# A four-layer graph network on one core: ten engine walks written out without loops, and five smaller edits

### What is the reference?

```python
x = _layernorm(x + gcn(x))                    # neighbour sums, x @ W, layer norm, relu
x = _layernorm(x + conv_layers(x))            # three attention layers, 2 heads of 128
x = _layernorm(x + sage(x))                   # mean of neighbours, two products, batch norm
x = _layernorm(x + angle(x, edge_attr_128))   # attention, 8 heads of 16, gate, layer norm

# one attention layer (conv); angle has the same softmax over the edges of a target
alpha = (q[tgt] * (k[src] + e)).sum(-1) / sqrt(HEAD_DIM)
a = exp(alpha - segment_max(alpha, tgt)[tgt])
msg = (v[src] + e) * a / segment_sum(a, tgt)[tgt]
h = elu(segment_sum(msg, tgt).mean(heads) + x @ Wskip + bskip)
x = _layer_norm(x + h, ln_g, ln_b)

# batch norm, at the end of sage
out = (out - mean) * rsqrt(var + 1e-5) * gamma + beta

# the end of angle, x being its input
beta = sigmoid(concat([out, x_r, out - x_r]) @ Wbeta)
out = beta * x_r + (1 - beta) * out
out = (out - mu) / sqrt(var + 1e-5) * ln_gamma + ln_beta
return x + relu(out)            # and the outer line adds x once more: x + (x + relu(...))
```

### What does the change do?

- `walk` is called with `cut` 1 in conv and in angle, on every engine: no loop is left there, and all seven turns are written out with constant wait values. Sage, batch_norm and the setup keep theirs.
- In the first conv layer the seven loads of `beta` (the `ln_b` row of the last layer) go out behind the first record loads and count on a semaphore of their own; GpSimd waits for them ahead of its first use of `beta`, and no longer ahead of its walk.
- At the end of sage the root of the batch norm's variance is taken by ScalarE (`Ln`, then `Exp`) with one Newton step on VectorE, in place of a `pow` of one row of 128 elements on GpSimd.
- In angle the input is no longer doubled by ScalarE. The affine row is halved instead, at the start, and the second norm takes a quarter of the epsilon.
- In angle the seven `bn_stats` of the first norm alternate with the seven mixing instructions, and `sums` comes two columns earlier.
- In gcn the store of the running sums is asked for two chunks later in SyncE's walk.

```diff
@@ gcn
-              [], prep=True, sp_stages=[(3, keep)], begin=begin, sp_end=kept,
+              [], prep=True, sp_stages=[(1, keep)], begin=begin, sp_end=kept,
@@ conv
-            w_loads += [(beta[:, j, :], k.a["L1_gnn_ln_b"][k.L - 1].partition_broadcast(P)) for j in range(J)]
+            beta_in = sem("beta_in")
...
                 def one(t, u):
+                    if shift and u == 1 - EAHEAD:
+                        for j in range(J):
+                            sp.dma_start(beta[:, j, :], k.a["L1_gnn_ln_b"][k.L - 1].partition_broadcast(P)).then_inc(beta_in, 16)
...
-                walk(k, sp, one, EAHEAD, STORE)
+                walk(k, sp, one, EAHEAD, STORE, 1)
...
                         if shift and j == 6:
+                            if isinstance(t, int) and t == 0 and u == 0:
+                                pool.wait_ge(beta_in, 16 * J)
                             pool.dma_start(rows(k.res)[:, c.n, :], flat(beta), accum_op=ALU.add).then_inc(shifted, 16)
...
-                if shift:
-                    pool.wait_ge(w_in, 16 * len(w_loads))
-                walk(k, pool, one, 0, -ADD if last else 0)
+                walk(k, pool, one, 0, -ADD if last else 0, 1)
...
-                walk(k, dve, one, SCORE + 1, 5 if last else 3)
+                walk(k, dve, one, SCORE + 1, 5 if last else 3, 1)
@@ sage
-                pool.wait_ge(asked, 1)
-                pool.tensor_tensor(row[:, 2, :], row[:, 2, :], k.root[0:1, :].to_broadcast([1, D]), ALU.pow).then_inc(rooted, 1)
...
+                act.wait_ge(asked, 1)
+                act.activation(row[:, 3, :], row[:, 2, :], ACT.Ln).then_inc(rooting, 1)
+                act.wait_ge(rooting, 1)
+                act.activation(row[:, 3, :], row[:, 3, :], ACT.Exp, scale=-0.5).then_inc(rooted, 1)
...
-                step(dve.tensor_tensor(sh[:, 0:D], f(2), gb[:, 0, :], ALU.mult))
+                step(dve.tensor_tensor(f(4), f(3), f(3), ALU.mult))
+                step(dve.tensor_tensor(f(4), f(4), f(2), ALU.mult))
+                step(dve.tensor_scalar(f(4), f(4), -0.5, 1.5, ALU.mult, ALU.add))
+                step(dve.tensor_tensor(f(3), f(3), f(4), ALU.mult))
+                step(dve.tensor_tensor(sh[:, 0:D], f(3), gb[:, 0, :], ALU.mult))
@@ angle
-        first, second = PieceNorm(k, c, 0), PieceNorm(k, c, 1)
+        first, second = PieceNorm(k, c, 0), PieceNorm(k, c, 1, halved=True)
...
-                walk(k, pool, one, AHEAD, 6)
+                walk(k, pool, one, AHEAD, 6, 1)
...
-                        if j == 2 and c2.there:
-                            i = c2.slot(UB)
-                            wait(act, turned, c2.count(J, J))
-                            act.activation(own[:, i], own[:, i], ACT.Copy, scale=2.0).then_inc(doubled, 1)
...
+                begin(dve.tensor_scalar(k.ln_g[:], k.ln_g[:], 0.5, None, ALU.mult))
+                begin(dve.tensor_scalar(k.ln_b[:], k.ln_b[:], 0.5, None, ALU.mult))
...
-                    for i in range(J):
-                        ins = dve.scalar_tensor_tensor(...)
-                    ins.then_inc(mixed, 1)
+                    mixed_at = [None] * J
+                    for i in range(J + 1):
+                        if i < J:
+                            ins = dve.scalar_tensor_tensor(...)
+                            if i < J - 1:
+                                mixed_at[i] = order.put(ins)
+                            else:
+                                ins.then_inc(mixed, 1)
+                        if i > 0:
+                            if i < J:
+                                order.land(mixed_at[i - 1])
+                            else:
+                                dve.wait_ge(mixed, c.count(1, 1))
+                            ins = dve.bn_stats(out=first.raw[:, i - 1, :], in_=v[:, i - 1, :])
+                    first.taken = order.put(ins)
...
-                        if c2.there:
-                            if j == 2:
-                                first.stats(dve, order, y[:, c2.slot(2)])
-                            if j == 3:
-                                first.sums(dve, order, c2)
+                        if c2.there and j == 0:
+                            first.sums(dve, order, c2)
...
-                walk(k, dve, one, SCORE, 5)
+                walk(k, dve, one, SCORE, 5, 1)
```

More of the change, by code:

```diff
@@ L435, in _ @@
                 pool.memset(k.root[:], -0.5).then_inc(pooled, 1)
-                pool.memset(k.eps[:], PieceNorm.LN_SCALE * EPS).then_inc(pooled, 1)
+                pool.memset(k.eps[:, 0:1], PieceNorm.LN_SCALE * EPS).then_inc(pooled, 1)
+                pool.memset(k.eps[:, 1:2], PieceNorm.LN_SCALE * EPS / 4).then_inc(pooled, 1)
                 pool.memset(upper[:], 1.0).then_inc(pooled, 1)
                 pool.memset(lower[:], 1.0).then_inc(pooled, 1)
-                pool.wait_ge(pooled, 7)
+                pool.wait_ge(pooled, 8)
                 pool.iota(slot_i[:], pattern=[[1, COLS]], base=0, channel_multiplier=COLS).then_inc(consts, 1)
@@ L773, with __init__ @@
     LIFT = 1.5 * 2.0 ** (1.0 / 3.0)
-    def __init__(self, k, c, i):
+    def __init__(self, k, c, i, halved=False):
         sb = lambda n, s, d=F32: c.enter_context(k.nc.sbuf_tensor(k.name(n), s, d))
         self.k = k
+        self.eps, self.lift = (EPS / 4, k.eps[:, 1:2]) if halved else (EPS, k.eps[:, 0:1])
         self.raw = sb(f"raw{i}", [P, JN, 6])
@@ L803, in log @@
         act.wait_ge(self.radicand, c.count(1, 1))
-        act.activation(self.guess[:, i], self.mv[:, i, :, 1], ACT.Ln, bias=self.k.eps[:, 0:1], scale=self.LN_SCALE).then_inc(self.logged, 1)
+        act.activation(self.guess[:, i], self.mv[:, i, :, 1], ACT.Ln, bias=self.lift, scale=self.LN_SCALE).then_inc(self.logged, 1)
         act.wait_ge(self.logged, c.count(1, 1))
@@ L817, in root @@
         if n == 1:
-            self.at = order.put(dve.scalar_tensor_tensor(t, self.mv[:, i, :, 1], EPS, t, ALU.add, ALU.mult))
+            self.at = order.put(dve.scalar_tensor_tensor(t, self.mv[:, i, :, 1], self.eps, t, ALU.add, ALU.mult))
         elif n == 2:
@@ L1105, with __init__ @@
 class RowNorm:
-    def __init__(self, k, c, i):
+    def __init__(self, k, c, i, halved=False):
         sb = lambda n, s: c.enter_context(k.nc.sbuf_tensor(k.name(n), s, F32))
         self.k = k
+        self.eps = EPS / 4 if halved else EPS
         self.raw, self.mv = sb(f"row_raw{i}", [P, 6]), sb(f"row_mv{i}", [P, 2])
@@ L1116, in run @@
         step(dve.bn_aggr(out=self.mv[:], in_=self.raw[:]))
-        step(dve.tensor_scalar(self.mv[:, 1:2], self.mv[:, 1:2], EPS, None, ALU.add))
+        step(dve.tensor_scalar(self.mv[:, 1:2], self.mv[:, 1:2], self.eps, None, ALU.add))
         dve.nop().then_inc(self.asked, 1)
@@ L1919, in _ @@
                 pe.wait_ge(w_in, 16 * len(w_loads))
-                walk(k, pe, one, SCORE + 1, 1)
+                walk(k, pe, one, SCORE + 1, 1, 1)
             @b.scalar
@@ L1983, in one @@
                             norm2.log(act, c5)
-                walk(k, act, one, SCORE + 1, 6 if last else 3)
+                walk(k, act, one, SCORE + 1, 6 if last else 3, 1)
             @b.vector
@@ L2328, in sage @@
             sem(x) for x in ("turned1", "copied1", "made1", "asked1", "rooted1", "ready1", "put")]
-        counted1, ready, spread, asked, rooted = [sem(x) for x in ("counted1", "ready", "spread", "asked", "rooted")]
+        counted1, ready, spread, asked, rooting, rooted = [sem(x) for x in ("counted1", "ready", "spread", "asked", "rooting", "rooted")]
         p_j, p_t, p_z, p_c = n.p_t[0][0], n.p_t[1][0], n.p_m[0], n.p_m[1]
@@ L2620, in angle @@
         in_order = [sem(f"in_order{i}") for i in range(2)]
-        gate_in, gate_out, gated, part_in, doubled, mixed, resid = [
-            sem(x) for x in ("gate_in", "gate_out", "gated", "part_in", "doubled", "mixed", "resid")]
+        gate_in, gate_out, gated, part_in, mixed, resid = [
+            sem(x) for x in ("gate_in", "gate_out", "gated", "part_in", "mixed", "resid")]
         recf = rec[:].bitcast(F32)
@@ L2661, in _ @@
                     sp.dma_start(tile, ap).then_inc(w_in, 16)
-                walk(k, sp, one, EAHEAD, 4)
+                walk(k, sp, one, EAHEAD, 4, 1)
                 for u in range(UB):
@@ L2726, in _ @@
                 pe.wait_ge(w_in, 16 * len(w_loads))
-                walk(k, pe, one, SCORE + 1, 0)
+                walk(k, pe, one, SCORE + 1, 0, 1)
             @b.scalar
@@ L2786, in one @@
                                 ins.then_inc(part_in, 1)
-                walk(k, act, one, SCORE + 1, 5)
+                walk(k, act, one, SCORE + 1, 5, 1)
             @b.vector
@@ L2863, in mix @@
                     dve.wait_ge(gated, c.count(1, 1))
-                    for i in range(J):
-                        ins = dve.scalar_tensor_tensor(heads(v[:, i, :], W), heads(value_of(c.slot(UB), i), V)[:, :, 0:W], g[:, 2, i : i + 1],
-                                                       heads(v[:, i, :], W), ALU.mult, ALU.add)
```

(15 more changed lines are left out.)

### What does the profiler show before the change?

The page is one execution under the profiler, slowest core; times in us unless marked ns, Lnnn a source line. Parts: engine busy times, 40 slices in busy tenths (PEclk is TensorE's granted clock), DMA queues, the critical chain, the costliest instruction groups (busy, mean ns, idle before and its releaser), DMA issues. The chain is left out here.

```text
span 6850.3 us, 128866 instructions
## 1 busy us (share of the span) xinstructions
PE 4894.0 (71%) x27083; PEld 3641.8 (53%) x27083; DVE 5672.4 (83%) x28701; ACT 4764.6 (70%) x13748; POOL 4200.1 (61%) x4100
## 2 busy tenths in 40 slices
PE   4133233334999969999959888867996669888881
PEld 1022222223777757777746666645654547666661
DVE  9856778774999978999959999985775868999996
ACT  0006778873989967998949888983554647888884
POOL 7757777745666626555445555516774445777774
PEclk8555555556999989999979999988998989999995
DMA  3349996544777745555536666645664863444441
GB/s 102 98 100 153 169 171 135 126 115 121 215 208 219 215 133 162 182 183 179 172 114 171 176 175 174 174 129 159 206 205 167 294 234 131 149 147 149 139 149 42
DMA packets 645445, 1102.70 MB, mean 161 GB/s; under 512 B 268429, under 2 KB 403416, under 8 KB 644690
## 3 DMA queue, kind: packets, MB, share of 16 engines
q1 hardware_dynamic: 507730, 816.19, 38.7%
q0 software_dynamic: 137088, 280.47, 17.3%
HBM read 578.27 MB, written 544.97 MB: 164 GB/s over the span
## 5 line engine op out<-in xcount | busy, mean ns | idle before, releaser
L1857 POOL DMA_INDIRECT xs<-tab,rec x1176 | 1211.8, 1030 | 684.7 <-issue 298.9
L1948 ACT ACTIVATE z<-p_a 128x512 f32<-128x512 f32 x1176 | 696.4, 592 | 269.5 <-PE p_a L1788 263.3
L1942 ACT ACTIVATE st<-xs,cb 128x128 f32<-128x128 f32 x2352 | 808.4, 396 | 0.7 <-DVE cg L1579 0.7
L1893 PE MATMUL p_a<-w_all,xt 128*128 128x256 f32 x2352 | 737.8, 396 | 33.5 <-ACT xt L1933 30.2
L1896 PE MATMUL p_y<-w_all,xt 128*128 128x258 f32 x2352 | 728.1, 391 | 35.5 <-DVE cA L2013 34.8
L2048 DVE SCALAR_TENSOR_TENSOR st<-st,cg 128x128 f32<-128x128 f32 x2352 | 710.1, 341 | 9.5 <-ACT st L1942 7.3
L1014 PE MATMUL p_m<-b_rows,ones_bf 3*128 3x512 bf16 x224 | 100.2, 447 | 693.4 <-ACT z L1057 693.4
L2013 DVE CUSTOM_DVE_ANT_0 junk<-p_y,xs 128x129 f32<-128x129 f32 x2352 | 578.0, 281 | 17.8 <-PE p_y L1896 17.2
L1792 PE MATMUL p_m<-w_all,z 128*128 128x128 f32 x2352 | 582.6, 330 | 0.0
L1933 ACT ACTIVATE xt<-p_t 128x256 f32<-128x256 f32 (+1 forms) x1221 | 442.9, 363 | 152.6 <-PE p_t L1881 128.8
L2681 POOL DMA_INDIRECT xs<-res,rec x392 | 430.6, 1098 | 192.7 <-issue 89.9
(11 more groups left out here) (756 smaller groups left out, 16598.6 us busy)
## 6 DMA issues: line engine op xcount, KB each, us to landing
states<-st SPq DMA_DIRECT2D x168, 910.0 KB
own<-tab SPq DMA_DIRECT2D x168, 448.0 KB
tab<-o SPq DMA_DIRECT2D x168, 448.0 KB
runs<-run SPq DMA_DIRECT2D x112, 448.0 KB
tab<-out SPq DMA_DIRECT2D x112, 448.0 KB
x<-tab SPq DMA_DIRECT2D x112, 448.0 KB, 4.4
xd<-tab SPq DMA_DIRECT2D x168, 192.0 KB
angles<-st SPq DMA_DIRECT2D x56, 532.0 KB, 3.1
```

Of the source, the lines that this page charges most:

```text
L1857: pool.indirect_dma_start(xs[:, i, j, 0:D], None, table, bass.IndirectOffsetOnAxis(ap=rec[:, i, SRC, j : j + 1], axis=0)).then_inc(got_in[ ...
L1893: ins = pe.matmul(p_a[two(own_c, own_i)][:, 2 * D : 4 * D], xt[:, two(c, i), D : 2 * D], k.w_own[:], start=True, stop=True)
L1942: ins = act.activation(state_of(r, j)[:, h, :], xs[:, c.slot(UB), j, 0:D], ACT.Copy, scale=co.b[:, c.slot(2), h, j : j + 1])
L1948: act.activation(z[:, c.slot(RING), j, :], p_a[two(c, j)][:], ACT.Copy).then_inc(st_copied, 1)
```

### What were the times without the change?

| | us |
|---|---|
| median of 3 runs | 6860.3 |
| lowest and highest run | 6849.98, 6865.59 |
| the profiled execution's own time | 6851.8 |
| its span in the trace | 6850.3 |
| VectorE busy | 5672.4 (83%) |
| TensorE busy | 4894.0 (71%) |
| ScalarE busy | 4764.6 (70%) |
| GpSimd busy | 4200.1 (61%) |

### What was expected?

It took VectorE and TensorE to bound conv and GpSimd's indirect DMAs angle. Conv jumps 43, root 19, angle 6 and the two starts 10 sum to 78 us, from 6860.3 to 6782, range 6745 to 6818.

### Did it help?

Run time went down by 1.7%.

The changed kernel takes 6743.1 us (median of 8 runs, 6737.4 to 6752.8); the kernel before, run beside it, 6864.4 us (8 runs). The ratio is 0.9828, 95% interval 0.9818 to 0.9839: 118 us, 1.7% faster. The forecast was 6782 us, with a range of 6745 to 6818: the direction holds, the gain is half as large again, and the time lies 2 us under the range.

What follows compares the result with a forecast made beforehand.

Steps and rivals of the forecast that it cites:

- The jumps in conv: Conv layers: the dips every eight chunks are the loops' jumps back; written out, 38 us go, 43 with the clock.
- a clock that sags behind the jumps: Conv layers: a clock sagging (0.96) behind the dips, a few us more, taking the jumps' 38 us to 43.
- The root at the end of sage: End of sage: VectorE's 20.9 us wait for GpSimd's row goes, steps of 2 us together come; gives 19 us.
- Angle: Angle stage: bound by GpSimd's indirect DMAs, so dropped doubling and interleaved statistics buy next to nothing; 6 us in all.
- 6 us from GpSimd's own jumps and the drain: Angle stage: 6 us gained from GpSimd's own four jumps back and from the drain.
- The two starts: First conv layer's moved beta loads and gcn's later store: 5 us each, the store the less certain.
- The other side: All engines: straight-line code fetched too slowly, 2 us more in each of 20 turns, about 6881 us; slower: 0.04.

### Why was the prediction right in direction and too small?

**The main cause.** Writing out the loops of the three conv layers gave 54 of the 105 us by which the traced execution became shorter: with all loops put back, and all else kept, the layers grew by 13.8, 13.6 and 26.6 us, and with the loops alone written out they shrank by 13.3, 15.4 and 25.2. It is the jump from a loop's end back to its head and not the loop's body: with each turn in a loop that runs once, so that every wait takes its value from a register and nothing jumps back, the layers stayed within 4 us of the changed kernel. And it is VectorE's jump above all: put back into these layers on VectorE alone the loops cost 84.5 us, on ScalarE alone 22.5, on TensorE, GpSimd and SyncE together 6.1. Against the traces the forecast of 78 us was short by 11 us in the conv layers' loops, 7 in angle and 6 in gcn.

**The jumps in conv: mechanism right, size too small.** The prediction read the dips of all engines every eight chunks as jumps back and priced them by the busy time that TensorE (first two layers) or VectorE (third) lost in 40 us: 8, 10 and 20 us, with a few more for the clock 43. They were worth 54. The step that failed is that price, most of all TensorE's lost busy time in the first two layers: there a chunk that ends with a jump took 17.5 to 18.6 us in place of 15.0, 3.1 more in the mean, where TensorE's busy time showed 1.7 and 2.5, and the two layers gave 13.3 and 15.4 us. The third gave 25.2 where 20 were put. The few us for a clock that sags behind the jumps have little support: over the steady part of the third layer TensorE's granted clock was 0.96 of full speed with the loops and 0.97 without, of the first 1.00 both times, and of the second 0.99 and 1.00. VectorE's idle time behind its 12 jumps, 46.1 us, was a nearer price, and some of the rest is the chunk after, which was over a microsecond long behind several jumps.

**The root at the end of sage: right.** The forecast was 19 us: the 20.9 us wait for GpSimd's `pow` goes, and two activations and four small VectorE steps come, 2 us together. From the step ahead of the root to the step behind it VectorE's path took 20.96 us before and 1.97 after, so 19.0 less; in that are 0.31 us for each activation and 0.28, 0.28, 0.21 and 0.28 for VectorE's four. Sage as a whole became 17.6 us shorter between the two traces.

**Angle: the cause was wrong.** The prediction said that GpSimd's issue of indirect DMAs bounds the stage, which the traces bear out (29 in 40 us before and after, busy 31.42 and 31.47), and concluded that the interleaved statistics and the dropped doubling buy next to nothing, with 6 us from GpSimd's own jumps and the drain. Angle gave 13.2 us. Its loops are the least of it: written out alone they gave 0.7 us, put back into the changed kernel they cost 4.6, and a jump of GpSimd's own took 0.2 us. Putting the statistics back in their own place cost 15.1 us, putting the doubling back 5.3. The failed step is that what VectorE does can't change GpSimd's pace: with the statistics back the 784 issues took 870.0 us of GpSimd, with them interleaved 859.4. The other traces agree: 867.7 and 870.8 us in the two other kernels without the interleaving, 855.4 to 863.1 in the four others with it. Which of VectorE's instructions lengthens an issue was not tried. The last stretch of angle before shows the issue with little beside it (us; busy time and count of PE, PEld, DVE, ACT, POOL; clock, DMA share, GB/s): VectorE is busy 13.41 of 40 us there, and 29 issues of the result's scatter took 28.88, 1.00 us each, where the same scatter takes 1.10 in the steady part.

```profile
6760.00:6800.00 40.00, 0.00 (x0) 0.00 (x0) 13.41 (x60) 13.71 (x38) 28.88 (x29) 0.50 0.13 50
```

The Trainium skill, "Trainium Architecture — The Big Picture", section "What this means for kernel authors", says that within the engines' side of SBUF only the port pair of VectorE and GpSimd contends, by an exclusive lock. The direction here agrees, but TensorE and the DMA engines were quieter in that stretch too, and the lock itself no run here shows.

**The two starts: one right, one too small.** Moving the `beta` loads behind the first records was put at 5 us; in two kernels without loops there the first conv layer took 948.3 us with the loads in their old place and 942.3 with them moved: 6. The later store of gcn was put at 5 us as the less certain; gcn fell by 11.4 us between the two traces, and in the kernels traced later it took 1186.5 to 1194.8 us with the store moved and 1205.3 without. The store is the only edit in gcn, so these are its gains, within a scatter of 8 us among the five later traces with the store moved. What recurs is the longest of GpSimd's waits for records, 34.8 and 37.3 us in the two kernels with the store unmoved and 14.0 to 14.2 in all six with it moved; one wait of VectorE, 23.3 and 25.4 us, is gone with it. That the store's own wait held the record loads back fits this, but is not shown.

**The other side.** The prediction named straight-line code that must be fetched too fast as the strongest way to a slower time, 6881 us. Nothing of it is seen: away from the turns' ends a chunk of the first two layers took 15.0 us in the loop and 15.0 written out. Yet more code was brought in: the two instruction queues moved 6.04 MB before and 6.77 after (queue, kind: packets, MB, share of the 16 DMA engines). Before:

```profile
q14 instruction: 517, 4.24, 0.2%
q8 instruction: 110, 1.80, 0.1%
```

After:

```profile
q8 instruction: 196, 3.21, 0.2%
q14 instruction: 435, 3.56, 0.2%
```

### What carries over to other kernels?

Look behind a loop's branch on each engine before counting what a loop costs: here a jump back was 0.06 to 0.3 us on some engines and in some stages, and 2.4 to 6.4 on others. Only the long ones are worth writing out, and only where that engine bounds the stage: in conv VectorE's loops cost 84.5 us, in angle VectorE's, with jumps over 4 us long, cost 0.3. A wait whose named releaser finished long ago, at the first instruction of a body, is the jump itself, and the sum of that line is a better price than the busy time lost in windows, though a low one (46.1 us where the loops cost 54, 61.7 where they cost 84.5). Where GpSimd's issue of indirect DMAs bounds a stage, the order of VectorE's work beside it is worth a run, even if VectorE is not the bound.

### What did the runs show of the hardware?

A jump's price depended on the engine and on the length of the body (instructions that the trace before records from one branch to the next, waits among them; time from the branch to the engine's next instruction):

| engine | body, instructions | us |
|---|---|---|
| VectorE, sage and batch_norm | 246, 259 | 0.22 to 0.28 |
| VectorE, gcn | 629 | 6.4 |
| VectorE, conv 1 and 2 | 970 | 2.9 to 3.9 |
| VectorE, conv 3 | 1,124 to 1,126 | 5.4 to 5.9 |
| VectorE, angle | 913 | 3.3 to 3.8 |
| ScalarE, sage and batch_norm | 120 to 134 | 0.20 to 0.23 |
| ScalarE, gcn and conv | 429 to 551 | 2.9 to 6.0 |
| ScalarE, angle | 601 to 603 | 2.4 to 2.6 |
| TensorE, conv | 888, and 728 matmuls | 0.06 |
| GpSimd and SyncE, conv | 194 to 234 | 0.2 to 0.3 |
| GpSimd, angle | 262 | 0.2 |

The Trainium skill, "Runtime: NRT & Kernel Launch", section "Instruction fetch mechanics", says that an engine's instruction memory holds 512 instructions, TensorE's 2,048, that it is refilled ahead in order in blocks of 256, and that a taken branch to a place outside the two blocks it holds waits for a fetch. The table agrees in kind: short bodies and TensorE's jump for nothing, long ones pay. ScalarE's bodies of 429 and 477 instructions paid some 3 to 6 us, so being under 512 was not enough here: on the engines other than TensorE the runs put the step between 262 and 429.

The traces' DMA records agree. With the loops on VectorE alone, each of its 16 jumps in conv and angle has one to three packets of instruction queue q14, 8 KB each, starting between the branch and the next instruction, the first of them 1.8 to 3.5 us behind the branch; over the whole run that queue has one packet in 14 us. In the trace before, from conv on, none of the 64 jumps of 0.06 to 0.28 us on VectorE, ScalarE, TensorE and GpSimd has one. For which engine a packet is fetched, the records do not say.

Not expected, and open: in conv VectorE's jump was longer with the loop on VectorE alone (12 jumps, 61.7 us) than with loops on all engines (43.5 us).
